# A vision transformer tower: rows stored without their mean, and slot logits scaled along the tokens instead of normalised rows

**Profile.** How to read it: one execution, slowest core, us unless ns; L and a number is a source line. 1 busy time by engine, 2 the same in 40 slices (tenths; PEclk the granted TensorE clock), 3 DMA queues, 4 the chain that set the end, 5 groups by cost and what they waited for, 6 DMA issues and landing times.

```text
span 1228.3 us, 32121 instructions
## 1 busy us (share of the span) xinstructions
PE 1177.7 (96%) x12430; PEld 802.9 (65%) x12430; DVE 489.8 (40%) x1685; ACT 687.8 (56%) x1232; POOL 96.8 (8%) x236
## 2 busy tenths in 40 slices
PE   7899999999999999999999999998999899998996
PEld 4566667666666667666666676675666466666764
DVE  1134322433243323432343224347888322222665
ACT  1455545555555555555555455568999633332576
POOL 1000000000000000000000000000000111110663
PEclk8899999999999999999999999998999999999998
DMA  5112111221112111211121111016561599998796
GB/s 188 41 51 89 59 49 49 67 80 49 49 59 88 49 49 52 95 49 49 49 88 59 49 49 59 11 51 201 209 212 50 215 422 421 421 421 324 215 275 202
DMA packets 50605, 161.68 MB, mean 132 GB/s; under 512 B 6038, under 2 KB 28480, under 8 KB 38400
## 3 DMA queue, kind: packets, MB, share of 16 engines
q1 hardware_dynamic: 32960, 148.27, 33.0%
q10 hardware_dynamic: 17600, 12.78, 3.3%
HBM read 138.61 MB, written 22.41 MB: 131 GB/s over the span
## 4 chain that ended last, share of the span: by engine, by line
PE 79%; ACT 11%; issue 3%; DMA 3%; ACTq 2%; SPq 1%; DVE 1%; POOL 0%; DVEq 0%; POOLq 0%
PE psum L534 13%; PE psum L461 11%; PE psum L550 7%; PE psum L478 6%; PE psum L471 6%; PE psum L778 4%; ACT arena L1036 4%; PE psum L482 4%; PE psum L515 4%; PE psum L590 3%; PE psum L565 3%; PE psum L752 3%; DMA arena<-in_w 2%; PE psum L594 2%; PE psum L520 2%
## 5 line engine op out<-in xcount | busy, mean ns | idle before, releaser
L845 ACT ACTIVATE arena<-psum,arena 98x784 f32<-98x784 f32 x384 | 329.9, 912 | 273.7 <-PE psum L534 273.7
L534 PE MATMUL psum<-arena 32*98 32x196 f32 x3072 | 177.5, 344 | 6.4 <-ACT arena L845 6.4
L1152 DVE TENSOR_TENSOR arena<-psum,arena 98x384 f32<-98x384 f32 x64 | 32.7, 553 | 371.7 <-PE psum L594 371.7
L534 PEld LDWEIGHTS psum<-arena 32*98 32x98 f32 x3072 | 114.8, 159 | 66.4 <-issue 56.7
L461 PE MATMUL psum<-arena 128*128 128x392 f32 x384 | 135.6, 501 | 1.0 <-DVE arena L1136 1.0
L461 PEld LDWEIGHTS psum<-arena 128*128 128x128 f32 x384 | 70.4, 190 | 56.1 <-issue 9.3
L550 PE MATMUL psum<-arena 98*32 98x196 f32 x2048 | 98.4, 331 | 0.0
L1136 DVE TENSOR_SCALAR arena<-psum,arena 64x392 f32<-64x392 f32 x64 | 43.4, 678 | 103.0 <-PE psum L482 102.5
L550 PEld LDWEIGHTS psum<-arena 98*32 98x32 f32 x2048 | 60.0, 109 | 30.6 <-issue 16.2
L478 PE MATMUL psum<-arena 128*128 128x392 f32 x192 | 73.4, 518 | 5.9 <-DVE arena L1128 5.9
L471 PE MATMUL psum<-arena 128*64 128x196 f32 x768 | 72.5, 338 | 0.7 <-ACT arena L852 0.7
(11 more groups left out here) (126 smaller groups left out, 1744.0 us busy)
## 6 DMA issues: line engine op xcount, KB each, us to landing
arena<-in_w SPq DMA_DIRECT2D x64, 1152.0 KB, 14.8
arena<-in_x SPq DMA_DIRECT2D x31, 1176.0 KB, 5.2
arena<-residual_rows SPq DMA_DIRECT2D x64, 294.0 KB
residual_rows<-arena SPq DMA_DIRECT2D x32, 294.0 KB
out<-arena ACTq DMA_DIRECT2D x32, 294.0 KB
slot_outputs<-arena ACTq DMA_DIRECT2D x32, 96.0 KB, 7.2
arena<-slot_outputs SPq DMA_DIRECT2D x64, 48.0 KB, 3.9
arena<-in_x SPq DMA_DIRECT2D x2, 588.0 KB, 4.5
```

Source lines behind the costliest of these rows:

```text
L534: last = mm(ps_sc[0:TP, c, t * NTOK:(t + 1) * NTOK], k_s[rows, cols(i, t)], qm[p.par][g][rows, i * NTOK:(i + 1) * NTOK], start=True, stop= ...
L845: fn(dst.rearrange("p a t n -> p a (t n)"), ps_sc[0:TP, strips, 0:TWO], ACT.Sigmoid, bias=abias, scale=float(D) ** -0.5).then_inc(sig_done, 1)
```

**Starting point.**

| what | value |
|---|---|
| time, median of 3 runs | 1241.46 us (1237.91 to 1241.86) |
| the profiled execution's own time | 1230.05 us |
| its span | 1228.3 us |
| TensorE (PE) busy | 1177.7 us, 96% |
| ScalarE (ACT) busy | 687.8 us, 56% |
| VectorE (DVE) busy | 489.8 us, 40% |
| GpSimd (POOL) busy | 96.8 us, 8% |
| chain of work that ended last | PE 79%, ACT 11% |
| transposes of the first pair of the slot stage | at 824.21 us |
| last product of the slots' inputs | at 959.58 us |

**Reference program.**

```python
h = tok(x)                                       # (64, 196, 192)
h = layernorm(h + attn(h))                       # residual rows r -> h1
# slot stage, on x = h1
xn = x * rsqrt(mean(x * x) + 1e-5) * norm_weight
tok = xn / max(norm(xn), 1e-5)
sl = slots / max(norm(slots), 1e-5) * scale[:, None]
logits = einsum('sd,btd->bst', sl, tok)
dispatch_w = softmax(logits, axis=-1)            # over tokens
combine_w = softmax(logits, axis=-2)             # over slots
y = einsum('btd,bst->bsd', xn, dispatch_w)
...                                              # each slot: fc1, gelu, fc2
out = layernorm(h + einsum('bsd,bst->btd', y, combine_w))
```

**Change tried.** VectorE subtracts the row means in place with one operation over four rows of 192, and multiplies by the norm's weights with another; the centred rows are what is stored. The slot stage uses the centred rows as they come from DRAM, in a ring of eight buffers in place of four. The factor of a token, which no longer multiplies its row, multiplies its logits instead: a table of factors is transposed on TensorE, written to DRAM and read back with each row repeated over 64 partitions, into the places of `comb`, where it lies until the combine weights of the same pair overwrite it. The dispatch weights are multiplied by the table `gb` (the reciprocal root) in place of `nrm`. The last images' sums of squares move from steps 1 to 3 of the slot stage to steps 4 to 6, and their roots from step 5 to step 10. The slot stage's loop over steps is written out.

```diff
 SLOTS_AT = 4
 YRING = 4
+ROWS = 8
+FIRST = 4
 WAHEAD = 5
 WRING = 6
-TABLE_OPS = 5
+TABLE_OPS = 4
 EARLY = IMG2 - 3
-ROOTS_AT = 5
+ROOTS_AT = 10
 RAMP = {1: 4, 2: 6, 3: 4}
 LCOEF_AT = 10
 RING = 4
...
 def route(engine, step, first=-1):
-    for n in range(first, 2 * RING):
+    for n in range(first, NPAIR + 4):
         step(Step(n // RING, n % RING))
-    with engine.Fori(2, NPAIR // RING - 1) as i:
-        for u in range(RING):
-            step(Step(i, u))
-    for u in range(RING + 4):
-        step(Step(NPAIR // RING - 1, u))
 class Layout:
...
 def vit_tower(nc, x, wp, bp, attn_bias, wqk, wqk_lo, bqk, masks, wv, wv_lo, bv, wo, wo_lo, bo, slots, scale, w1, b1, w2, b2,
               norm_w, norm_c, norm_y, ident_d, out):
+    g_dram = nc.dram_tensor("row_factors", (NB * TT, TP), F32, kind="Internal").ap()
     r_dram = nc.dram_tensor("residual_rows", (IMG2, TP, 4 * D), F32, kind="Internal").ap()
     y2_dram = nc.dram_tensor("slot_outputs", (NPAIR, 2, NB, D), F32, kind="Internal").ap()
...
         sst = [p1.take(TP, 4) for _ in range(2)]
         p2 = Layout(arena, work_at)
-        rin = [p2.take(TP, 4, D) for _ in range(RING)]
-        h1s = [p2.take(TP, 2, TT, D) for _ in range(RING)]
+        rin = [p2.take(TP, 4, D) for _ in range(ROWS)]
+        gsT = p2.take(128, TP)
         hT2 = [p2.take(KP, 2, KT, NTOK) for _ in range(2)]
-        ones = p2.take(128, NTOK)
         zs = [p2.take(128, NTOK) for _ in range(2)]
         pt = [p2.take(128, NTOK) for _ in range(2)]
         ez = [p2.take(TP, TT, 2 * NS) for _ in range(2)]
...
         slots_dve, tables_dve, tables_act, slT_done, slwT_ready = (sem(n) for n in (
             "slots_dve", "tables_dve", "tables_act", "slT_done", "slwT_ready"))
         r_out = [sem("r_out0"), sem("r_out1")]
-        r_in = [sem(f"r_in{u}") for u in range(RING)]
+        r_in = [sem(f"r_in{u}") for u in range(ROWS)]
+        c_ready, gsT_done, gsT_ready = sem("c_ready"), sem("gsT_done"), sem("gsT_ready")
+        g_out = sem("g_out")
+        g_in = [sem("g_in_first"), sem("g_in_early"), sem("g_in_late")]
         rq_in = [sem(f"rq_in{u}") for u in range(RING)]
-        ones_set, dg_ready = sem("ones_set"), sem("dg_ready")
+        dg_ready = sem("dg_ready")
         gs_ready = sem("gs_ready")
-        h1_ready = [sem("h1_ready0"), sem("h1_ready1")]
         (hT2_done, hT2_ready, lg_done, zs_ready, nmt_ready, zr_done, mx_ready, zm_ready,
          ez_ready, sm_ready, rc_ready, en_ready, pt_ready, rzt_ready, d_done, dr_ready, e_done,
          comb_ready, y_done, ys_ready, yT_done, yT_ready) = (sem(n) for n in (
...
                 sp.dma_start(tile, src).then_inc(const_in, 16)
             def store_r(p):
-                sp.wait_ge(r_ready, 2 * p.n + 2)
+                sp.wait_ge(c_ready, p.n + 1)
                 sp.dma_start(r_dram[bass.ds(p.n, 1)].rearrange("a p n -> (a p) n"),
                              rt[p.par].rearrange("p n d -> p (n d)")).then_inc(r_out[p.par], 16)
...
                     store_r(r_at)
                     load_x(x_at)
-            def load_r(p):
-
-                if later(p, RING):
-                    for s in h1_ready:
-                        sp.wait_ge(s, p.n - RING + 1)
-                sp.wait_ge(r_out[p.par], 16 * (p.n // 2 + 1))
-                sp.dma_start(rin[p.ring].rearrange("p n d -> p (n d)"),
-                             r_dram[bass.ds(p.n, 1)].rearrange("a p n -> (a p) n")).then_inc(r_in[p.ring], 16)
+            def load_r(n):
+
+                if n >= ROWS:
+                    sp.wait_ge(y_done, n - ROWS + 1)
+                sp.wait_ge(r_out[n % 2], 16 * (n // 2 + 1))
+                sp.dma_start(rin[n % ROWS].rearrange("p n d -> p (n d)"), r_dram[n]).then_inc(r_in[n % ROWS], 16)
+
+            def load_factors(part, first, last):
+                rows = g_dram[4 * first:4 * last, :].rearrange("(n u t) p -> u n (t p)", u=2, t=TT)
+                for u in range(2):
+                    sp.dma_start(comb[NS * u:NS * u + NS, first:last, :],
+                                 rows[u].unsqueeze(0).to_broadcast([NS, last - first, NTOK])).then_inc(g_in[part], 16)
             def load_w1(n):
...
                 sp.dma_start(rq[i.ring].rearrange("p n d -> p (n d)"),
                              r_dram[bass.ds(i.n, 1)].rearrange("a p n -> (a p) n")).then_inc(rq_in[i.ring], 16)
-            for n in range(IMG2 - 4, IMG2 - 1):
+            for n in range(IMG2 - 4, IMG2 - 2):
                 store_r(at(n))
-            for u in range(RING):
-                load_r(ringed(0, u))
-            store_r(at(IMG2 - 1))
-            for n in range(RING, NPAIR):
-                load_r(ringed(0, n))
-                if n == 6:
+            for n in range(ROWS):
+                load_r(n)
+            store_r(at(IMG2 - 2))
+            sp.wait_ge(gsT_ready, 1)
+            sp.dma_start(g_dram[0:4 * EARLY, :], gsT[0:4 * EARLY, :]).then_inc(g_out, 16)
+            sp.wait_ge(g_out, 16)
+            sp.wait_ge(tokL_done, IMG2)
+            load_factors(0, 0, FIRST)
+            load_factors(1, FIRST, EARLY)
+            for n in range(ROWS, NPAIR):
+                load_r(n)
+                if n == ROWS + 1:
+                    store_r(at(IMG2 - 1))
                     sp.wait_ge(kept, 2 * IMG2)
-                k = (n - 6) // 2
-                if n % 2 == 0 and 0 <= k < 2 * WAHEAD:
+                    for s in r_out:
+                        sp.wait_ge(s, 16 * (IMG2 // 2))
+                if n == 2 * ROWS:
+                    sp.wait_ge(gs_ready, 2)
+                    sp.dma_start(g_dram[4 * EARLY:, :].rearrange("c p -> p c"), gs[:, 4 * EARLY:], allow_slow_non_contiguous=True).then_inc(g_out, 16)
+                    sp.wait_ge(g_out, 32)
+                    load_factors(2, EARLY, IMG2)
+                k = (n - ROWS - 1) // 2
+                if n % 2 and 0 <= k < 2 * WAHEAD:
                     (load_w1, load_w2)[k % 2](k // 2)
             sp.wait_ge(yT_ready, NPAIR)
             sp.wait_ge(comb_ready, NPAIR)
...
                 for k in range(KT):
                     last = tr(ps_g[1][0:KP, k * NS:(k + 1) * NS], slot_sq[:, k * KP:(k + 1) * KP], ident[0:NS, 0:NS])
                 last.then_inc(slT_done, 1)
+                pe.wait_ge(gs_ready, 1)
+                tr(ps_g[1][0:4 * EARLY, 2 * NS:2 * NS + TP], gs[:, 0:4 * EARLY], ident[0:TP, 0:TP]).then_inc(gsT_done, 1)
             def step(p, first=False, next_too=True, second_too=True):
...
             def h_transposed(p):
                 if not later(p, 1):
                     pe.wait_ge(sig_done, 12 * IMG2)
-                for s in h1_ready:
-                    pe.wait_ge(s, p.n + 1)
+                pe.wait_ge(r_in[p.n % ROWS], 16 * (p.n // ROWS + 1))
                 if later(p, 1):
                     pe.wait_ge(hT2_ready, p.n)
                 for u in range(2):
                     o = tiles(bank(u), KP, NTOK)
                     for k in range(KT):
                         for t in range(TT):
-                            last = tr(o[:, k, t * TP:(t + 1) * TP], h1s[p.ring][:, u, t, k * KP:(k + 1) * KP],
+                            last = tr(o[:, k, t * TP:(t + 1) * TP], rin[p.n % ROWS][:, TT * u + t, k * KP:(k + 1) * KP],
                                       ident[0:TP, 0:TP])
                     last.then_inc(hT2_done, 1)
...
                     pe.wait_ge(ys_ready, p.n)
                 for t in range(TT):
                     for u in range(2):
-                        last = mm(bank(6)[NS * u:NS * u + NS, 0:D], dr[p.par][:, t, u, :], h1s[p.ring][:, u, t, :],
+                        last = mm(bank(6)[NS * u:NS * u + NS, 0:D], dr[p.par][:, t, u, :], rin[p.n % ROWS][:, TT * u + t, :],
                                   start=t == 0, stop=t == TT - 1)
                 last.then_inc(y_done, 1)
...
             roots(0, EARLY)
             step(at(IMG2 - 1), next_too=False)
-            def normalise(p):
-
-                if isinstance(p.n, int) and p.n in (0, EARLY):
-                    act.wait_ge(gs_ready, 1 + p.n // EARLY)
-                act.wait_ge(r_in[p.ring], 16 * (p.turn + 1))
-                if later(p, 4):
-                    act.wait_ge(y_done, p.n - 3)
-                for t in range(TT):
-                    row = bass.ds(4 * p.n + t, 1)
-                    last = fn(h1s[p.ring][:, 0, t, :], rin[p.ring][:, t, :], ACT.Identity, bias=gb[:, row],
-                              scale=gs[:, row])
-                last.then_inc(h1_ready[0], 1)
-
             def hT2_out(p):
                 for u in range(2):
                     act.wait_ge(hT2_done, 2 * p.n + u + 1)
...
             def comb_out(p):
                 act.wait_ge(e_done, p.n + 1)
+                act.wait_ge(zs_ready, p.n + 1)
                 fn(comb[:, bass.ds(p.n, 1), :].rearrange("p a n -> p (a n)"),
                    bank(5)[:, 0:NTOK], ACT.Copy).then_inc(comb_ready, 1)
...
             def act_step(s):
```

(54 more changed lines are left out.)

**Estimate beforehand.** The prediction took ScalarE to bound the slot stage and TensorE the attention stage. 31 pairs 0.3 us shorter give 10 us, with perhaps 2 us lost and 2 us won: about 10 us less, 1231.5 us, range 1224 to 1239.5.

**After the run.** The kernel now needs 1.1% less time.

| | before | changed |
|---|---|---|
| time, median of 6 runs | 1235.84 us (1232.72 to 1241.86) | 1223.57 us (1214.46 to 1275.46) |
| changed / before | | 0.9893, 95% interval 0.9849 to 0.9936 |
| the profiled execution's own time | 1230.05 us | 1214.46 us |
| its span | 1228.3 us | 1212.6 us |
| transposes of the first pair of the slot stage (TensorE's timeline) | 824.14 us | 823.99 us |

The change makes the kernel about 1.1% faster by the ratio, 13 us; the medians lie 12.3 us apart. The median of before moved from 1241.46 us (3 runs) to 1235.84 us once the three runs beside the changed kernel were added.

What follows compares the result with a forecast made beforehand.

Steps and rivals of the forecast that it cites:

- ScalarE sets the pace and hands over to TensorE: Slot stage: ScalarE, busy 19.79 of 20 us, was the limit; without its two normalising activations a pair, TensorE becomes it.
- The new pair at 3.62 us: Slot stage: a steady pair falls from 3.92 to about 3.6 us, gaining 0.3 us; 31 pairs make 10 us.
- ScalarE at about 2.9 us a pair: Slot stage: ScalarE's work falls to about 2.9 us a pair, 0.98 us being removed with overlap counted.
- The late sums and roots: 2 us lost: Slot stage: the last images' sums and roots still lie there, where VectorE is fuller; perhaps 2 us lost.
- the first pairs: 2 us won: Start of the slot stage: the first pairs no longer wait for normalised rows; perhaps 2 us won.
- The attention stage hides the longer weighting: Attention stage: VectorE gets 0.25 to 0.35 us more a pair, within 0.64 us of slack; nothing reaches TensorE.
- The factors' trip through DRAM in time for the first logits: Before the slot stage's first logits: about 10 us lie between the transposed factors and those logits.
- What follows the slot stage keeps its length: Expert stage: starts earlier with its length unchanged, since the end of the slot stage triggers its weight loads.
- The predicted time: Whole kernel: 1231.5 us, from 1224 to 1239.5; faster 0.82, within 0.3% 0.12, slower 0.06.

**Why the direction was right and the gain was sized too small.**

The main cause of the gain, by the runs: in the slot stage of the kernel before ScalarE was full (busy 19.81 of 20 us from 870 to 890 us) and a pair of images took 3.92 us; without its two normalising operations a pair takes 3.41 us, and TensorE is the full engine (20.00 of 20 us). With two such operations of ScalarE put back alone, the result of which nobody used, its step was 3.93 us again at full clock, and TensorE waited 0.32 us for it at the end of that stretch. With VectorE's two put back alone a steady pair stayed at 3.41 us. With the normalising taken out of the kernel before (and the ring of eight rows and the written-out loop put in) it took 3.41 us too.

- **ScalarE sets the pace and hands over to TensorE.** Right. Four more transposes on TensorE lengthened the pair to 3.74 us, so TensorE's work is the new limit.
- **The new pair at 3.62 us, from TensorE's busy share of the kernel before (18.46 of 20 us) times 3.92 us.** This is the step that failed. The measured pair is 3.41 us, so the saving is 0.51 us and not 0.3 us: over the 22 pairs of the steady stretch 11.4 us (86.34 - 22 x 3.407) instead of 6.6. The busy share of an engine that waits once in each pair is no floor of its period: the matmul ahead of the wait is shown to its end (0.27 us), while the next one can start 0.11 us after it started. Of 0.57 us from start to start at that place only 0.30 us was shown as idle, and 0.46 us of it could be had. Another 0.04 us came behind it: the next product starts 0.81 us after transposes that waited (874.99 to 875.80) and 0.77 us after those that did not (872.95 to 873.72 in the changed kernel). The Trainium skill says in its page Perfetto Trace Analysis (Identifying the Most-Contended Engine) that the busy share of matmuls is not a good measure of how close TensorE is to its limit, because pipelined instructions look smaller in the trace. The trace agrees: by 92% busy there was room for 3.92 / 3.62 = 8% more pairs, and 3.92 / 3.41 = 15% more came once the wait was gone.
- **ScalarE at about 2.9 us a pair.** Too low, without effect on the outcome: it is busy 19.03 / 20 x 3.41 = 3.24 us a pair, still under TensorE's 3.41. The records of ScalarE overlap while it is full: the two normalising operations are recorded as 0.98 us together, but the operation behind them starts 0.87 us after they do (881.80 to 882.67 us in the kernel before). Its step without them can be estimated at 3.93 - 0.87 = 3.06 us if nothing holds it up.
- **The late sums and roots: 2 us lost; the first pairs: 2 us won.** Only in part to be told apart. From the first transposes to the first product of the slots' inputs the changed kernel is 1.3 us shorter (13.45 against 14.74), but some of the late sums of the kernel before lie in that stretch and none of the changed kernel's. The four steps with the late sums take 16.4 us in the changed kernel, 2.8 us over 4 x 3.41. The step of the late roots costs 2.8 us there, with 2.5 us of waits; it was paid before too, some steps earlier, with 2.6 us of waits. One wait was not foreseen: a load of rows landed 1.3 us late for TensorE behind the late factors' trip and the weights, in a step 1.5 us longer than the others.
- **TensorE's granted clock was not in the sum.** In the profile of before it was 0.80 from 850 to 855 us and 0.52 from 855 to 860 us, where the late sums and roots had TensorE busy 3.51 of 5 us ahead of the fall and 3.53 of 5 us around it; that is (0.20 + 0.48) x 5 = 3.4 us of missing clock. The profiled execution of the changed kernel kept 1.00 there, and through the roots' step too, although TensorE was busy only 2.47 of 5 us in it. This is chance in part: other executions of the changed kernel have mean clocks of 0.976 and 0.977 and spans 13.6 and 14.4 us longer.
- **The account of the profiled pair of executions.** 14.4 us = 0.15 in an earlier start of the stage + 1.3 to the first product of the slots' inputs + 5.8 over the next six pairs (29.1 against 23.2 us; the kernel before has its roots' step and its missing clock here) + 7.1 over the following 22 pairs (86.3 against 79.2 us; 11.4 from the shorter pair, less 2.8 for the roots' step that now falls here and 1.5 for the late rows). The last three pairs take 7.3 us in both.
- **The attention stage hides the longer weighting.** Right in its outcome: the slot stage begins 0.15 us earlier, not later. The two operations were estimated at 0.95 us each and took 0.958 us. What they add was put at 0.25 to 0.35 us a pair, against 4 x 414 ns; but the four old operations overlap in the record and took 1.44 us to the start of the next one (317.76 to 319.20 us), the new two 1.98 us (317.54 to 319.52), 0.54 us more. The slack ahead of the values' eviction, 0.64 us a pair, was enough for that and shrank to 0.20.
- **The factors' trip through DRAM in time for the first logits.** Right: the store is issued at 818.07 us, the loads from 820.00 us, and VectorE's first product with them starts at 830.01 us, waiting for TensorE's logits.
- **What follows the slot stage keeps its length.** Nearly right: from the last product of the slots' inputs to the end, experts and combining, it is 266.7 us before and 265.4 us after.
- **The predicted time.** 1231.5 us was 10 us below the median of three runs of before, 1241.46 us. The median of six runs is 1235.84 us. The measured time of 1223.57 us lies 7.9 us under the forecast and 0.4 us under its range: the base was 5.6 us too high and the gain, 12.3 us between the medians, 2.3 us too small. That the base moved is chance of the executions timed, the shorter pair is not.

What putting the late work later is worth stays open. With it back at the old steps the kernel took 1226.15 us in the median, and all its executions had a mean clock of 0.977 or less; the kernel before with its normalising left out, which has it there too, had 0.978 to 0.983 in five executions and lost 9.7 us to half clock in the profiled one. The changed kernel was at 0.987 to 0.991 in three of six and at 0.935 to 0.977 in the others. So the later place goes with more executions at nearly full clock, but six against four and five executions, on a chip that also gives the kernel before anything from 0.923 to 0.989, show neither how much nor that the place is the cause: with the late place kept and four more transposes a pair, one execution had 0.987 and three 0.963 to 0.973.

**What to carry to other kernels.**

When one engine is full and TensorE waits for it once in each period, TensorE's floor is the sum of the distances from start to start of its instructions without the wait, not its busy share. Read it from the timeline: take a place where two such instructions follow each other without a wait, and put that distance in place of the one with the wait. Here that gives 3.92 - 0.57 + 0.11 = 3.46 us, against 3.62 by the busy share and 3.41 measured. Durations of instructions that overlap in the record don't add up to time for ScalarE and VectorE either: 4 x 414 ns of VectorE were 1.44 us. When a full engine is relieved, look also at single steps with table loads or extra sums: a hole that they leave in TensorE's work can be followed by a stretch at half clock that costs more than the hole.

**What the runs showed of the hardware.**

- **Half clock after a hole, but not after every hole.** TensorE's granted clock fell to 0.50 (1.2 GHz) after 5 us with 3.02 us of matmuls (late work at the old steps) and after 5 us with 2.97 us (normalising left out of the kernel before), and stayed at 1.00 after 5 us with 2.47 us in the changed kernel. With VectorE's load put back one execution shows both: half clock from about 852 us, after 5 us with 3.97 us, and 1.00 all through a later 5 us with 2.47 us. It stayed low although TensorE was busy all the time, for 24 to 34 us in the first two and for more than 130 us with ScalarE's load put back (20.00 of 20 us busy in each stretch from 880 to 1000 us). A pair then took 6.26 us instead of 3.41, and ScalarE's extra 0.98 us cost nothing.
- **GpSimd's small copy waits for VectorE's operations with two inputs in SBUF.** The copy of eight numbers on 98 partitions took 319 ns before and 859 ns after (mean of 27). In both kernels it starts beside an operation of VectorE with two inputs in SBUF, the weighting of one row group before (414 ns) and the subtraction of the means after (958 ns). The one copy of the changed kernel that lies beside an operation with one input in PSUM and one in SBUF (844.71 us, in the slot stage) took 191 ns. One copy in GpSimd's timeline of the changed kernel, and VectorE's subtraction beside it in VectorE's:

```profile
317.69 0.86 POOL L1075 COPY arena<-arena 98x8 f32 x1 [21.55 <-DVE arena L1168]
```

```profile
317.54 0.96 DVE L1174 TENSOR_TENSOR arena<-arena 98x768 f32<-98x768 f32 x1
```

  It ends at 318.55 us (317.69 + 0.86), just after VectorE's operation (317.54 + 0.96 = 318.50 us). The Trainium skill says so in its page SBUF — State Buffer (Who interferes with whom): a VectorE instruction with two SBUF inputs contends with a GpSimd instruction that reads SBUF. The trace agrees in the end of the copy. It costs nothing here, GpSimd being idle 21 us ahead of it.
